# Six Pool operations dealt out over a chunk, a cast of the next batch's x on ACT, stores and loads at the chunk's end

## The chip, the cores and the metric

One core of a Trainium2 chip. The metric is the device time of one execution in microseconds; the median of several runs is compared. Engines: PE (matrix multiply), DVE (VectorE), ACT (ScalarE), POOL (GpSimd), SP (SyncE, which here only issues DMAs).

## What is computed

Two layers on x of shape 4 x 256 x 64 x 64 (batch, channels, 64 x 64 positions; n = 4096 positions per batch). Layer 0 is self-attention over the positions, with f as both query and key and x itself as value; layer 1 is a binarized 3 x 3 convolution with batch statistics and a residual.

```python
f = einsum('kc,bcn->bkn', w1, x) + b1                    # 16 rows
attention = softmax(einsum('bkn,bkm->bnm', f, f), axis=-1)
x = x + 0.1 * einsum('bcm,bnm->bcn', x, attention)       # layer 0
...
y = conv3x3(sign(x), alpha * sign(weights))              # layer 1
x = (y - mean) * rsqrt(var + 1e-5) * gamma + beta + x
```

## The kernel before

The attention works on chunks: `t` = 0 to 31, eight to a batch (`b, q = divmod(t, 8)`), each of 512 query positions. A chunk runs over the batch's 4096 keys in 16 groups `g` of two blocks of 128 keys. One loop over `(t, g)` is written out on every engine, and `n = 16 t + g` is a step; each engine has its own program in its own order and waits on semaphores for the others. Everything is done in a high and a low part, since TensorE rounds its fp32r operands: P (the exponentials of a group, 128 x 1024) is split into Ph (rounded) and Pl = P - Ph, and x^T is split into xh and xl.

In one step, for steady chunks:

- PE: two energy matmuls for group n+2 into `ee`, the first of two "scan" matmuls (they look 24 groups ahead for the row maxima and sums of the softmax, into two banks `sc`), then for each half `c` of the channels 12 matmuls that add into `accb`/`acct` (the two 64-row halves of the array work on the lower and the upper 64 keys of a block, so they run in pairs): first the eight with Ph, then the four with Pl. Behind the first 12 stands the second scan. That is 28 matmuls.
- ACT: the exponential P of group n+2 (line 429), two block sums (line 439, an exponential with an accumulator).
- DVE: the maximum of the first scan (line 510), Pl of group n+1 (line 520, `lower`), the maximum of the second scan. In the order of its queue, the second maximum stands behind Pl. ACT's block sum waits for the maximum, and a scan waits for the block sum of two scans before.
- POOL: Ph of group n+2 (line 637, `round_p`).

At the end of chunk t: `copy_bottom` (ACT, line 449) copies the lower accumulator to `tb`, one half of the channels in group 15 and the other in group 0 of the next chunk; `scale_top` (DVE, line 531) multiplies the upper one with R, the reciprocal softmax denominators broadcast to all partitions, into `tc`. PE's first matmuls of the next chunk wait for both. Then Pool's `add_x` finishes the chunk in three operations for each half c, 128 x 512 each: tb * R (line 643), + tc (line 646), + the residual x (line 649) into `xres`. In the kernel before all three of half 0 stand behind Pool's round of group 0 of the next chunk, and all three of half 1 behind that of group 1. `store_x2` writes the finished chunk to HBM, `load_res` loads the x of a later chunk into the same buffer (two buffers), `load_r` loads R; SP issues them in groups 4 and 5, where its queue waits for Pool's last addition.

In groups 8 and 9 of a chunk DVE finishes the softmax statistics of the next one (`row_max`, `row_sum`), with one small exponential on ACT in group 9 (line 477); SP sends them on as rows of the next chunk's energies (`shift_rows`, group 11), which PE needs at group 14. `energy_rows` (group 1) and `scan_rows` (group 9) copy rows of f for later chunks.

Work for the next batch is spread over a batch's chunks. In chunks q = 1 to 4, groups 5 and 12, PE projects a piece of f (plain fp32 matmuls), ACT copies it, DVE makes its high and low part. `lower_x` splits the next batch's x^T in eight pieces of 128 x 1024: `split_at` puts five into chunk q = 7 (groups 3, 6, 9, 12, 15) and three into chunk q = 0 of the batch itself (groups 2, 5, 8), 24 pieces in all; on Pool, a cast xh (line 628), then xl = x - xh (line 630). The pieces land in three buffers, and `load_xt` waits for an xl to free one.

In the last two chunks the rounding of P is done on ACT (`PA`), so Pool has no rounds there. The convolution follows behind a barrier; the diff doesn't touch it.

Of the kernel before, what the change touches and what calls it, by code (L numbers as in the profile page):

```python
# [10 lines left out]
ALU = mybir.AluOpType  # L11
# [6 lines left out]
CT = C // 128  # L18
# [7 lines left out]
CH = N // QC  # L26
NT = NB * CH
# [62 lines left out]
def attention(nc, x, xt, w1r, cols, wn, wt, rd, x2d, T0, shared):  # L90
# [5 lines left out]
    with ExitStack() as ctx:  # L96
# [113 lines left out]
        def _(sp):  # L210
# [72 lines left out]
            for t in range(-1, NT):  # L283
                b, q = divmod(t, CH)
                for g in range(G):
                    if g == 1 and 0 <= t + 1 < NT:
                        energy_rows(t + 1)
                    if t == -1 and g in (2, 4, 6, 8):
                        load_xt(XB + g // 2 - 1)
                    if t == 0 and g == 4:  # L290
                        load_xt(XG - 1)
                    if g == 4 and t >= 1:
                        store_x2(t - 1)
                    if g == 4 and t >= 0:
                        load_r(t)
                    if g == 5 and 0 <= t < NT - 1:
                        load_res(t + 1)
                    if g == 6 and t >= 0 and q < 4 and b < NB - 1:
                        for s in range(2):
                            load_piece((b + 1) * SL + q * 2 + s)  # L300
                    if g == 9 and t + 3 < NT:
                        scan_rows(t + 3)
                    if g == 11 and 0 <= t + 1 < NT:
                        shift_rows(t + 1)
                    if t >= 0 and q == CH - 1 and b < NB - 1:
                        if g == 0:
                            for m in range(XB):
                                load_xt((b + 1) * XG + m)
                        if g in (6, 8, 12, 14):
                            load_xt((b + 1) * XG + {6: 3, 8: 4, 12: 5, 14: 6}[g])  # L310
                    if t > 0 and q == 0 and g == 2:
                        load_xt(b * XG + XG - 1)
                    if t == NT - 3 and g == 13:
                        for c in range(CT):
                            sp.dma_start(xn[:, c, 0:TAPS * C], wt[c]).then_inc(w_in, 16)
                    if t == NT - 2 and g == 4:
                        sp.wait_ge(w_signed, CT)
                        for c in range(CT):
                            sp.dma_start(xn[:, c, 0:TAPS * C], wn[c]).then_inc(w_in, 16)
                    if t == NT - 2 and g == 15:  # L320
                        sp.wait_ge(al_done, CT)
                        sp.wait_ge(wk_done, 1)
                        sp.wait_ge(row_in, 64 * NT)
                        load_x2(sp, x2d, 0, xn, r0_in)
# [99 lines left out]
        def _(act):  # L424
# [34 lines left out]
            for t, g in steps:  # L459
# [17 lines left out]
                    nc.scalar.activation(wg[:], dd[:], ACT.Exp).then_inc(wg_done, 1)  # L477
                if projected(t, g) is not None:
                    copy_f(projected(t, g), ee)
                if t == NT - 2 and g in (0, 2):  # L480
                    c = g // 2
                    act.wait_ge(w_in, 16 * CT)
                    nc.scalar.activation(sw[c].rearrange("p t o -> p (t o)"), xn[:, c, 0:TAPS * C],
                                         ACT.Sign).then_inc(w_signed, 1)
# [7 lines left out]
        def _(dve):  # L492
# [94 lines left out]
            for t, g in steps:  # L587
# [14 lines left out]
                    block_max(2 * u + 1)  # L602
                if g == 8 and 0 <= t + 1 < NT:
                    row_max(t + 1)
                if g == 9 and 0 <= t + 1 < NT:
                    row_sum(t + 1)
                if projected(t, g) is not None:
                    make_t(projected(t, g))
# [10 lines left out]
        def _(pool):  # L619
            nc.gpsimd.memset(sr[:], 0.0).then_inc(fill_done, 1)  # L620

            def lower_x(m):
                k = slice(m % XG * 4, (m % XG + 1) * 4)
                pool.wait_ge(xt_in[m % XB], 16 * (m // XB + 1))
                if m >= XG:
                    b, r = divmod(m, XG)
                    pool.wait_ge(av_done, 2 * ((b * CH - 1) * G + 2 * r + 2))
                nc.gpsimd.tensor_copy(xh[:, k, :], landed[m % XB]).then_inc(xh_done, 1)
                pool.wait_ge(xh_done, m + 1)
                nc.gpsimd.tensor_tensor(xl[:, k, :], landed[m % XB], xh[:, k, :].bitcast(F32),  # L630
                                        ALU.subtract).then_inc(xl_done, 1)
# [1 line left out]
            def round_p(e):  # L633
# [2 lines left out]
                    pool.wait_ge(av_done, 2 * (e - RP + 1))  # L636
                nc.gpsimd.tensor_copy(Ph[:, e % RP, :], P[:, e % 2, :]).then_inc(ph_done, 1)  # L637

            def add_x(t, c):
                d = CT * t + c + 1  # L640
                pool.wait_ge(r_in, 16 * (t + 1))
                pool.wait_ge(bot_done, d)
                nc.gpsimd.tensor_tensor(tb[:, c, :], tb[:, c, :], R[:], ALU.mult).then_inc(scaled, 1)
                pool.wait_ge(scaled, d)
                pool.wait_ge(top_done, d)
                nc.gpsimd.tensor_tensor(tb[:, c, :], tb[:, c, :], tc[:, c, :], ALU.add).then_inc(joined, 1)
                pool.wait_ge(joined, d)
                pool.wait_ge(xres_in[t % 2], 16 * (t // 2 + 1))
                nc.gpsimd.tensor_tensor(xres[:, t % 2, c, :], tb[:, c, :], xres[:, t % 2, c, :],
                                        ALU.add).then_inc(x2_done, 1)  # L650
# [3 lines left out]
            for t, g in steps:  # L654
# [3 lines left out]
                    round_p(e)  # L658
                if 0 <= e < 4:
                    lower_x(4 + e)  # L660
                if g in (0, 1) and t >= 1:
                    add_x(t - 1, g)
                if split_at(t, g) is not None:
                    lower_x(split_at(t, g))
                if t == NT - 2 and g == 4:
# [3 lines left out]
                if t == NT - 1 and g in (8, 12):  # L669
                    k = g // 4 - 2  # L670
                    pool.wait_ge(signed, CT * (k + 1))
                    transform_unit(nc, pads[k], V[k], v_done)
            for c in range(CT):
                add_x(NT - 1, c)


# [267 lines left out]
```

## Time and profile before

| | us |
|---|---|
| median of 3 runs | 2233.4 (2232.89 to 2236.08) |
| the profiled execution's own time | 2246.53 |
| its span, first to last instruction | 2244.7 |
| attention: end of chunk 0 to end of chunk 29 on ACT | 157.4 to 1906.4 |
| last store of the attention issued by SP | 2021.1 |

The granted TensorE clock was 0.956 of full speed on average over the span. A row of a timeline gives start, duration, engine, line, operation and operands (out<-in), and in brackets how long the engine was idle just before and for whom it waited. A row of a window gives each engine's busy us in it. Matmul records overlap, so PE's busy time is no measure of its peak.

### The profile page before, as it was taken

What the parts mean: (1) busy time and instruction counts of PE and PEld (TensorE: products, weight loads), DVE (VectorE), ACT (ScalarE), POOL (GpSimd) and SP (SyncE); (2) the same over time, 40 slices, a digit from 0 to 9 for tenths busy, and PEclk for the clock granted to TensorE, in tenths of its full rate; (3) what the DMA queues carried; (4) which work ended last, traced back from release to release, by engine and by line L of the source; (5) the groups of instructions that cost most, each with busy time, mean ns of one, the idle gap of its engine ahead of it and who ended that gap; (6) DMA issues with size and microseconds to landing.
All of it is one profiled execution on the core that took longest, in us unless ns stands there. A gap on an engine that the chain in (4) does not pass through costs nothing. (4 is left out here: it accounts for less than half of the span.)

```text
span 2244.7 us, 40230 instructions
## 1 busy us (share of the span) xinstructions
PE 2034.6 (91%) x15232; PEld 1629.6 (73%) x15232; DVE 1668.0 (74%) x2199; ACT 1417.7 (63%) x2821; POOL 1193.3 (53%) x815
## 2 busy tenths in 40 slices
PE   5799999999899999999899999999999999989990
PEld 2387778887777877887688778887788877774440
DVE  4577777778877777778777777778777777756778
ACT  3576666666566666766666666666676667853326
POOL 2354454556755544557755445567655554265760
PEclk7699999999999999999999999999999999999995
DMA  4101110112211010012111100111000102316018
GB/s 157 46 5 47 47 47 27 28 28 75 73 47 28 26 45 28 28 57 66 54 47 47 47 26 28 28 58 51 27 29 28 28 28 69 104 52 234 0 36 338
DMA packets 54439, 127.06 MB, mean 57 GB/s; under 512 B 8432, under 2 KB 8688, under 8 KB 53744
## 3 DMA queue, kind: packets, MB, share of 16 engines
q1 hardware_dynamic: 54256, 124.61, 16.8%
q8 instruction: 116, 1.90, 0.4%
q14 instruction: 67, 0.55, 0.1%
HBM read 84.54 MB, written 33.62 MB: 53 GB/s over the span
## 5 line engine op out<-in xcount | busy, mean ns | idle before, releaser
L637 POOL CAST Ph<-P 128x1024 fp32r<-128x1024 f32 x480 | 644.5, 1347 | 835.2 <-ACT P L429 835.2
L439 ACT ACTIVATE sc<-sc,nb 128x512 f32<-128x512 f32 x1024 | 676.4, 661 | 559.6 <-DVE nb L510 559.3
L520 DVE TENSOR_TENSOR Pl<-P,Ph 128x1024 fp32r<-128x1024 f32 x512 | 756.4, 1477 | 158.5 <-POOL Ph L637 136.1
L510 DVE TENSOR_REDUCE nb<-sc 128x1 f32<-128x512 f32 x1024 | 690.0, 683 | 242.0 <-PE sc L349 241.4
L357 PE MATMUL acct<-Ph,xh 64*128 64x512 f32 x2048 | 827.4, 404 | 0.0
L357 PE MATMUL accb<-Ph,xh 64*128 64x512 f32 x2048 | 822.1, 401 | 0.0
L357 PE MATMUL accb<-Ph,xl 64*128 64x512 f32 x2048 | 811.9, 396 | 0.0
L357 PE MATMUL acct<-Ph,xl 64*128 64x512 f32 x2048 | 805.8, 393 | 0.0
L357 PE MATMUL accb<-Pl,xh 64*128 64x512 f32 x2048 | 649.2, 397 | 49.6 <-DVE Pl L520 49.6
L357 PE MATMUL acct<-Pl,xh 64*128 64x512 f32 x2048 | 651.1, 398 | 0.0
L429 ACT ACTIVATE P<-ee 128x1024 f32<-128x1024 f32 x512 | 524.8, 1025 | 86.8 <-PE ee L341 78.7
L349 PE MATMUL sc<-T,U 48*128 48x512 f32 x1024 | 437.0, 430 | 91.5 <-ACT sc L439 76.3
L357 PEld LDWEIGHTS accb<-Pl,xh 64*128 64x128 f32 x2048 | 377.7, 187 | 102.8 <-DVE Pl L520 81.5
L357 PEld LDWEIGHTS accb<-Ph,xh 64*128 64x128 f32 x2048 | 386.3, 189 | 50.5 <-issue 18.6
L357 PEld LDWEIGHTS accb<-Ph,xl 64*128 64x128 f32 x2048 | 387.0, 189 | 26.2
L357 PEld LDWEIGHTS acct<-Ph,xl 64*128 64x128 f32 x2048 | 385.1, 188 | 15.4
L357 PEld LDWEIGHTS acct<-Ph,xh 64*128 64x128 f32 x2048 | 382.7, 187 | 12.5
L357 PEld LDWEIGHTS acct<-Pl,xh 64*128 64x128 f32 x2048 | 376.6, 187 | 17.3
L341 PE MATMUL ee<-U,T 50*128 50x512 f32 x1024 | 332.7, 404 | 3.0 <-ACT Ph L434 2.0
L349 PEld LDWEIGHTS sc<-T,U 48*128 48x128 f32 x1024 | 195.1, 191 | 183.6 <-ACT sc L439 144.2
L439 ACT ACTIVATION_READ_ACCUMULATOR sc<-sc,nb 128x1 f32 x1024 | 204.3, 200 | 0.0
L341 PEld LDWEIGHTS ee<-U,T 50*128 50x128 f32 x1024 | 195.1, 191 | 12.6 <-ACT Ph L434 2.9
(104 smaller groups left out, 1422.9 us busy)
## 6 DMA issues: line engine op xcount, KB each, us to landing
wk<-xt SPq DMA_DIRECT2D x32, 512.0 KB, 4.0
xres<-x SPq DMA_DIRECT2D x32, 512.0 KB, 3.9
x<-xres SPq DMA_DIRECT2D x32, 512.0 KB, 3.0
R<-rd SPq DMA_DIRECT2D x32, 256.0 KB, 4.2
xn<-x SPq DMA_DIRECT2D x16, 512.0 KB, 11.7
xr<-x SPq DMA_DIRECT2D x16, 512.0 KB, 11.1
out<-xr SPq DMA_DIRECT2D x16, 512.0 KB, 3.4
An<-x SPq DMA_DIRECT2D x14, 512.0 KB, 5.5
```

Of the source, the lines that this page charges most:

```text
L341: return pe.matmul(ee[:, k * QC:(k + 1) * QC], T[b % 2][0:KS, m * 128:(m + 1) * 128], U[t % 2][0:KS, :], start=True, stop=True)
L349: pe.matmul(sc[v % 2][:], U[t % 2][S0:S0 + KE, i * 128:(i + 1) * 128], T[t // CH % 2][S0:S0 + KE, j * 512:(j + 1) * 512], start=True, stop ...
L357: return pe.matmul(to[:], w[rows, g * GM + k, c * 128:(c + 1) * 128], p[rows, s, k * QC:(k + 1) * QC], start=g == 0 and i == 0, stop=g == ...
L429: mm = nc.scalar.activation(P[:, e % 2, :], ee[:], ACT.Exp)
L439: nc.scalar.activation(sc[v % 2][:], sc[v % 2][:], ACT.Exp, bias=nb[:, t % 2, w:w + 1], accum_out=bsum[:, t % 2, w:w + 1]).then_inc(bsum_d ...
L510: nc.vector.tensor_reduce(nb[:, t % 2, w:w + 1], sc[v % 2][:], AX.X, ALU.max, negate=True).then_inc(nmax_done, 1)
L520: nc.vector.tensor_tensor(Pl[:, e % RP, :], P[:, e % 2, :], Ph[:, e % RP, :].bitcast(F32), ALU.subtract).then_inc(pl_done, 1)
L637: nc.gpsimd.tensor_copy(Ph[:, e % RP, :], P[:, e % 2, :]).then_inc(ph_done, 1)
```

## The change

- Pool's `add_x` is cut in three functions, `scale_bottom`, `join` and `add_x`. For half 0 of the finished chunk they stand behind the rounds of groups 1, 7 and 10 of the next chunk, for half 1 behind those of groups 4, 11 and 13. After the last chunk all six run in a row, as before.
- SP issues R's load in group 7 in place of 4, the store in group 14 in place of 4, the load of the residual in group 15 in place of 5.
- The cast xh of the 24 pieces of later batches is done on ACT, at the end of its step, behind the wait for the piece's load and for PE's last use of the old xh; Pool waits for it and does xl. The eight pieces of batch 0 stay on Pool.
- `row_sum` on DVE goes from group 9 to group 10.

```diff
--- before.py
+++ after.py
@@ -289,11 +289,11 @@
                         load_xt(XB + g // 2 - 1)
                     if t == 0 and g == 4:
                         load_xt(XG - 1)
-                    if g == 4 and t >= 1:
+                    if g == 7 and t >= 0:
+                        load_r(t)
+                    if g == 14 and t >= 1:
                         store_x2(t - 1)
-                    if g == 4 and t >= 0:
-                        load_r(t)
-                    if g == 5 and 0 <= t < NT - 1:
+                    if g == 15 and 0 <= t < NT - 1:
                         load_res(t + 1)
                     if g == 6 and t >= 0 and q < 4 and b < NB - 1:
                         for s in range(2):
@@ -477,6 +477,12 @@
                     nc.scalar.activation(wg[:], dd[:], ACT.Exp).then_inc(wg_done, 1)
                 if projected(t, g) is not None:
                     copy_f(projected(t, g), ee)
+                m = split_at(t, g)
+                if m is not None:
+                    b, k = divmod(m, XG)
+                    act.wait_ge(xt_in[m % XB], 16 * (m // XB + 1))
+                    act.wait_ge(av_done, 2 * ((b * CH - 1) * G + 2 * k + 2))
+                    nc.scalar.copy(xh[:, k * 4:(k + 1) * 4, :], landed[m % XB]).then_inc(xh_done, 1)
                 if t == NT - 2 and g in (0, 2):
                     c = g // 2
                     act.wait_ge(w_in, 16 * CT)
@@ -602,7 +608,7 @@
                     block_max(2 * u + 1)
                 if g == 8 and 0 <= t + 1 < NT:
                     row_max(t + 1)
-                if g == 9 and 0 <= t + 1 < NT:
+                if g == 10 and 0 <= t + 1 < NT:
                     row_sum(t + 1)
                 if projected(t, g) is not None:
                     make_t(projected(t, g))
@@ -621,11 +627,9 @@
 
             def lower_x(m):
                 k = slice(m % XG * 4, (m % XG + 1) * 4)
-                pool.wait_ge(xt_in[m % XB], 16 * (m // XB + 1))
-                if m >= XG:
-                    b, r = divmod(m, XG)
-                    pool.wait_ge(av_done, 2 * ((b * CH - 1) * G + 2 * r + 2))
-                nc.gpsimd.tensor_copy(xh[:, k, :], landed[m % XB]).then_inc(xh_done, 1)
+                if m < XG:
+                    pool.wait_ge(xt_in[m % XB], 16 * (m // XB + 1))
+                    nc.gpsimd.tensor_copy(xh[:, k, :], landed[m % XB]).then_inc(xh_done, 1)
                 pool.wait_ge(xh_done, m + 1)
                 nc.gpsimd.tensor_tensor(xl[:, k, :], landed[m % XB], xh[:, k, :].bitcast(F32),
                                         ALU.subtract).then_inc(xl_done, 1)
@@ -636,15 +640,18 @@
                     pool.wait_ge(av_done, 2 * (e - RP + 1))
                 nc.gpsimd.tensor_copy(Ph[:, e % RP, :], P[:, e % 2, :]).then_inc(ph_done, 1)
 
+            def scale_bottom(t, c):
+                pool.wait_ge(r_in, 16 * (t + 1))
+                pool.wait_ge(bot_done, CT * t + c + 1)
+                nc.gpsimd.tensor_tensor(tb[:, c, :], tb[:, c, :], R[:], ALU.mult).then_inc(scaled, 1)
+
+            def join(t, c):
+                pool.wait_ge(scaled, CT * t + c + 1)
+                pool.wait_ge(top_done, CT * t + c + 1)
+                nc.gpsimd.tensor_tensor(tb[:, c, :], tb[:, c, :], tc[:, c, :], ALU.add).then_inc(joined, 1)
+
             def add_x(t, c):
-                d = CT * t + c + 1
-                pool.wait_ge(r_in, 16 * (t + 1))
-                pool.wait_ge(bot_done, d)
-                nc.gpsimd.tensor_tensor(tb[:, c, :], tb[:, c, :], R[:], ALU.mult).then_inc(scaled, 1)
-                pool.wait_ge(scaled, d)
-                pool.wait_ge(top_done, d)
-                nc.gpsimd.tensor_tensor(tb[:, c, :], tb[:, c, :], tc[:, c, :], ALU.add).then_inc(joined, 1)
-                pool.wait_ge(joined, d)
+                pool.wait_ge(joined, CT * t + c + 1)
                 pool.wait_ge(xres_in[t % 2], 16 * (t // 2 + 1))
                 nc.gpsimd.tensor_tensor(xres[:, t % 2, c, :], tb[:, c, :], xres[:, t % 2, c, :],
                                         ALU.add).then_inc(x2_done, 1)
@@ -658,8 +665,13 @@
                     round_p(e)
                 if 0 <= e < 4:
                     lower_x(4 + e)
-                if g in (0, 1) and t >= 1:
-                    add_x(t - 1, g)
+                if t >= 1:
+                    if g in (1, 4):
+                        scale_bottom(t - 1, g // 4)
+                    if g in (7, 11):
+                        join(t - 1, g // 11)
+                    if g in (10, 13):
+                        add_x(t - 1, g // 13)
                 if split_at(t, g) is not None:
                     lower_x(split_at(t, g))
                 if t == NT - 2 and g == 4:
@@ -671,6 +683,8 @@
                     pool.wait_ge(signed, CT * (k + 1))
                     transform_unit(nc, pads[k], V[k], v_done)
             for c in range(CT):
+                scale_bottom(NT - 1, c)
+                join(NT - 1, c)
                 add_x(NT - 1, c)
 
 
```

## Rows read from the trace of the kernel before

**Rows 1.** The page, part 1: busy us, share of span, instructions by engine.

```profile
PE 2034.6 (91%) x15232; PEld 1629.6 (73%) x15232; DVE 1668.0 (74%) x2199; ACT 1417.7 (63%) x2821; POOL 1193.3 (53%) x815
```

**Rows 2.** Timeline of ACT, line 449: start us, us, engine, line, operation.

```profile
157.40 0.59 ACT L449 COPY tb<-accb 128x512 f32<-128x512 f32 x1
...
892.70 0.59 ACT L449 COPY tb<-accb 128x512 f32<-128x512 f32 x1
...
949.18 0.59 ACT L449 COPY tb<-accb 128x512 f32<-128x512 f32 x1
...
1007.36 0.59 ACT L449 COPY tb<-accb 128x512 f32<-128x512 f32 x1
...
1068.63 0.59 ACT L449 COPY tb<-accb 128x512 f32<-128x512 f32 x1
...
1132.82 0.59 ACT L449 COPY tb<-accb 128x512 f32<-128x512 f32 x1
...
1906.36 0.60 ACT L449 COPY tb<-accb 128x512 f32<-128x512 f32 x1
```

**Rows 3.** Timeline of ACT, line 429, one exponential per group, 694 to 722.

```profile
694.26 1.03 ACT L429 ACTIVATE P<-ee 128x1024 f32<-128x1024 f32 x1
...
699.81 1.03 ACT L429 ACTIVATE P<-ee 128x1024 f32<-128x1024 f32 x1 [1.37 <-PE ee L341]
...
703.01 1.03 ACT L429 ACTIVATE P<-ee 128x1024 f32<-128x1024 f32 x1 [0.18 <-PE ee L341]
...
706.25 1.03 ACT L429 ACTIVATE P<-ee 128x1024 f32<-128x1024 f32 x1 [0.15 <-PE ee L341]
...
713.03 1.02 ACT L429 ACTIVATE P<-ee 128x1024 f32<-128x1024 f32 x1
...
716.27 1.02 ACT L429 ACTIVATE P<-ee 128x1024 f32<-128x1024 f32 x1
...
722.12 1.01 ACT L429 ACTIVATE P<-ee 128x1024 f32<-128x1024 f32 x1
```

**Rows 4.** Timeline of POOL, 707 to 719 us.

```profile
707.34 1.54 POOL L637 CAST Ph<-P 128x1024 fp32r<-128x1024 f32 x1 [1.75 <-ACT P L429]
...
712.58 1.29 POOL L643 TENSOR_TENSOR tb<-tb,R 128x512 f32<-128x512 f32 x1
...
718.42 1.30 POOL L643 TENSOR_TENSOR tb<-tb,R 128x512 f32<-128x512 f32 x1
```

**Rows 5.** Timeline of DVE, line 520, in the same stretch.

```profile
706.76 1.22 DVE L520 TENSOR_TENSOR Pl<-P,Ph 128x1024 fp32r<-128x1024 f32 x1
...
713.35 1.61 DVE L520 TENSOR_TENSOR Pl<-P,Ph 128x1024 fp32r<-128x1024 f32 x1
...
718.50 2.30 DVE L520 TENSOR_TENSOR Pl<-P,Ph 128x1024 fp32r<-128x1024 f32 x1 [1.78 <-POOL Ph L637]
```

**Rows 6.** Timelines of ACT (first row) and PE, 705 to 721 us.

```profile
705.32 0.66 ACT L439 ACTIVATE sc<-sc,nb 128x512 f32<-128x512 f32 x1 [0.61 <-DVE nb L510]
...
707.36 0.40 PE L349 MATMUL sc<-T,U 48*128 48x512 f32 x1
...
720.86 0.49 PE L357 MATMUL accb<-Pl,xh 64*128 64x512 f32 x1 [0.63 <-DVE Pl L520]
```

**Rows 7.** Windows: us, busy PE, PEld, DVE, ACT, POOL, PEclk, DMA share, GB/s.

```profile
664.00:668.00 4.00, 3.32 (x22) 2.36 (x22) 2.59 (x4) 3.11 (x7) 1.04 (x1) 0.78 0.86 291
```

**Rows 8.** Timelines of POOL, DVE, ACT (line 429), 1037 to 1046 us.

```profile
1038.12 2.39 POOL L630 TENSOR_TENSOR xl<-wk,xh 128x1024 fp32r<-128x1024 f32 x1
...
1038.20 3.39 DVE L520 TENSOR_TENSOR Pl<-P,Ph 128x1024 fp32r<-128x1024 f32 x1
...
1037.63 1.03 ACT L429 ACTIVATE P<-ee 128x1024 f32<-128x1024 f32 x1
...
1045.23 1.03 ACT L429 ACTIVATE P<-ee 128x1024 f32<-128x1024 f32 x1
```

**Rows 9.** The page, part 6, DMA issues: count, KB each, us to landing.

```profile
x<-xres SPq DMA_DIRECT2D x32, 512.0 KB, 3.0
```

## The prediction

> **What bounds the kernel now.** First the page's busy shares [rows 1]: PE is busy 91% of the span, far ahead of DVE, ACT and Pool; but a share is an average, and PE records stay "busy" while they overlap, so I went on to how long a chunk takes. ACT copies the first half of the lower accumulator once per chunk, always at the same place, so the starts of these copies mark the ends of the chunks [rows 2]. From the end of chunk 0 (157.40) to the end of chunk 29 (1906.36) are 29 chunks of 16 groups: 1748.96 us. A quiet group takes 3.24 us, read from one exponential on ACT to the next (703.01 to 706.25) [rows 3]; in it PE has its 28 matmuls back to back, so this is PE's pace. 464 groups at that pace are 1503.4 us. The 24 groups with a projection of the next batch take 5.55 (694.26 to 699.81) [rows 3], 2.31 more each: 55.4 us, and that is PE work too. What is left, 1749.0 - 1503.4 - 55.4 = **190.2 us**, is PE waiting inside the chunks.
>
> Where does it sit? A chunk of 16 quiet groups would be 51.8. In rows 2 the plain chunk 13 takes 56.5 (4.7 over), plain chunk 14 58.2 (6.3 over), chunk 15, which splits x for the next batch, 61.3 (9.5 over), and chunk 16, which finishes that, 64.2 (12.4 over). Three pairs like the last two make 3 x 21.9 = 65.6; so the 23 plain ones hold 124.6, 5.4 each, between the two kinds shown. Inside a plain chunk the groups after Pool's six operations stretch: 716.27 to 722.12 is 5.85, against 3.24 just before [rows 3], and the next one is nearly as long. The reason is in the timelines of Pool, DVE and PE read side by side [rows 4 to 6]. Pool runs scale, join, add for one half behind one round, then again behind the next, so its next round comes late, DVE's subtraction Pl has no Ph to start with ("1.78 <-POOL Ph" at 718.50), and PE stands 0.63 before the matmuls with Pl at 720.86. The extra 1.6 us of about half the chunks goes with a dip of the granted clock, 0.78 of full speed right behind such a stall [rows 7], a mean over its levels of 2.4 and 1.2 GHz.
>
> **The price of one operation in one group.** Pool's operations and Pl never overlap in these rows. In a quiet group Pl runs 706.76 to 707.98, and the round that started at 707.34 ends at 708.88, 0.90 after Pl let go [rows 4, 5]. Where scale ran from 712.58 to 713.87, Pl, begun at 713.35, took 1.61; where scale ran from 718.42 to 719.72, Pl took 2.30, 1.08 after scale's end [rows 4, 5]. So in a group with one extra operation the two engines together need 1.22 + 0.90 + 1.29 = 3.41 us against 3.24. The operation follows the round at 708.88, ends at 710.17, and the next Pl, due at 706.76 + 3.24 = 710.00, is 0.17 late. Does PE feel that? Behind Pl on DVE stands the second maximum of the group, behind that on ACT its block sum, behind that on PE the scan that reuses the bank. The sum ends at 705.98 and that scan starts at 707.36 [rows 6]: at most 1.38 us to spare, less what the sum's accumulator read takes. A check of this: where Pool lowers a piece of x, the subtraction xl runs 1038.12 to 1040.51 and Pl waits for it 2.31 us [rows 8]; the two groups from 1037.63 to 1045.23 then take 7.60 in place of 6.48, 1.12 more, so 1.19 of the 2.31 was absorbed. I take 1.2. And the group 713.03 to 716.27, which has one scale behind its round, takes 3.24 already [rows 3].
>
> The Trainium skill, in "GPSIMD Engine Reference", section "Key points", says that Pool shares its SBUF interfaces with VectorE and contends with DVE instructions that have two SBUF inputs; Pl is one. It speaks against this change: dealing out doesn't make the operations smaller, and by it alone each of the 174 groups would run 3.41, a loss of 30 us of the gain; the trace agrees with the exclusion, and the 1.2 us to spare is what the rule leaves out.
>
> **Part by part.**
> *Six operations dealt out* over groups 1, 4, 7, 10, 11, 13. Five of them are 0.17 late, the one in group 11, behind group 10, 0.34; both are under 1.2, and a group without an operation has 3.24 - 2.12 = 1.1 to make it good. Cost 0. Gain: the whole stall of a plain chunk but the boundary. The boundary (706.25 to 713.03, two groups, 6.78 against 6.48 [rows 3]) keeps its 0.3: both accumulator copies on ACT and both scalings on DVE stay where they are. Without the stall there is nothing for the clock to dip behind.
> *row_sum from group 9 to 10.* It stood behind ACT's small exponential of the same group; now the exponential is a group old. Its own instructions on DVE mostly fit in DVE's idle time. The small excess it has now is inside the 4.7; I count it as gone.
> So 23 plain chunks: 124.6 - 23 x 0.3 = **117.7 us**.
> *High part of x on ACT.* Of 24 pieces Pool loses a cast and keeps xl (2.39 [rows 8]). ACT gains 24 copies; no row shows this one; the nearest is the exponential of the same shape from PSUM, 1.03 [rows 3], and nothing says that reading SBUF is free of a surcharge: I take 1.1, bounds 1.0 and 1.5. It stands behind the group's second block sum, and behind it stand the next exponential and two sums, which get 1.1 late and recover within a group, since ACT idles 0.61 before the second sum and 0.15 before the exponential of a quiet group [rows 3, 6]. But xl now waits for the copy, and the next round stands behind xl on Pool: round done at about 4.8 us after its usual place, Pl 1.35 late. Where the next group carries one of the six operations, that runs straight behind the late round, ahead of Pl: 1.35 + 1.29 = 2.6 late, 2.6 - 1.2 = 1.4 of PE. Chunks before a batch end lower in groups 3, 6, 9, 12, 15 with operations in 4, 7, 10, 13: 4 x 1.4, 0.3 for the fifth, about 1 for groups 10 and 11 with row_sum: 7.0. The first chunk of a batch lowers in 2, 5, 8 with a free group behind each: 3 x 0.3, and 1.4 for its boundary, where ACT carries the fifth copy and both accumulator copies: 2.3. So 3 x 9.3 = 27.9 of the 65.6 remain, a gain of **37.7**. Bounds: nothing remains (65.6) or each piece costs PE its xl and its copy, 24 x (2.39 + 1.1) = 84 (a loss of 18).
> *SP's queue.* R's load goes from group 4 to 7, behind the pieces of the next projection, and is wanted by DVE in group 15. The store goes from 4 to 14, past scan_rows and shift_rows, which no longer stand behind Pool's last addition; it now waits there for the addition of group 13. The load of the residual, at 15, waits for the store to land (3.0 [rows 9]), and holds up the energy rows of group 1 (wanted in 14) and, at a batch end, three loads of x (wanted by ACT in group 3, about 10 us after). Cover is a group or more everywhere: 0. If it goes, ACT's copy waits for a load with the exponentials behind it, at most 3 times.
> *Last two chunks.* Pool has no rounds there, so nothing paces it; the tail has the same six operations in the same order. 0.
>
> **Sum.** 117.7 + 37.7 = 155.4 us of the profiled execution of 2246.5 (span 2244.7): 2091.1. The median of the runs is 0.6% below the profiled one; times 2233.4/2246.5 this is **2079 us**.
>
> **Rivals.**
> (a) *The split gains nothing.* Pool-xl behind ACT's copy is a longer chain than cast and xl in one queue. At the upper bound, 84 in place of 27.9, +56: 2135. For it: three engines pass the piece on, and the six operations fall in neighbouring groups. Against: ACT has idle time and PE 1.2 to spare.
> (b) *The port leaks into every group.* If the operation goes ahead of Pl more often than I think, say 0.4 us of PE for each of 174 operations, +70: 2148. For: at 718.42 Pool went first though Pl was ready almost at once. Against: in the dealt-out order Pl is not ready until after the operation has run most of its length.
> (c) *Slower.* The port has no slack at all: every operation costs PE its own 1.29, 174 x 1.29 = 224 against the 155 it frees, some 2300 after the rest. It decides from 155/174 = 0.9 us for each operation on. Against: 713.03 to 716.27.
> (d) *It doesn't do what it says*: SP's new order makes R or the energy rows late, PE stands in group 14 or 15 of each chunk as long as it did in group 2, and the time stays near 2233. Against: a group of cover.
> (e) *Better*: nothing remains in the split chunks and at the boundary, all 190 goes: 2044.
>
> **How the numbers follow.** Forecast 0.62, own range 2055 to 2105; (a) 0.15, (b) 0.12, (c) 0.04, (d) 0.02, (e) 0.05. The range reaches to (a)'s bound and half way to (e): 2050 to 2135. About 0.2% is what a measurement of this kernel can tell from no change. Faster 0.94, same 0.02, slower 0.04.
>
> **What would show it.** Plain chunks of about 52.1 (56.8 with projections), no idle time of Pl behind Ph outside the split chunks, no clock under 1.00 in plain chunks; Pool's six operations at 1.3 each, one between two rounds; the first scaling ending just as the next Pl starts. In split chunks Pl of over 2 us or late by 2.6, about 59 and 54 us for the two. It is wrong if plain chunks stay over 53.5, if ACT waits for a load of x in front of its copy, or if PE waits on SP's rows in group 14.

## The result and the profile after

| | before | after |
|---|---|---|
| median of runs, us | 2234.2 (2232.9 to 2236.1) | 2105.7 (2103.5 to 2107.8) |
| profiled execution, us | 2246.5 | 2103.5 |

The ratio is 0.9424, 95% interval 0.9408 to 0.944: 128.5 us less. The forecast was 2079, range 2050 to 2135; the sign and the stated range held, what stalled the kernel was read rightly, and the size was 27 us too good: 2105.7 lies 0.7 above the forecast's own range of 2055 to 2105. The page of the changed kernel, span and busy shares (to be read beside rows 1):

```profile
span 2101.7 us, 40230 instructions
...
PE 1972.0 (94%) x15232; PEld 1644.2 (78%) x15232; DVE 1612.5 (77%) x2199; ACT 1448.7 (69%) x2845; POOL 1184.3 (56%) x791
```

PE runs the same 15232 matmuls in a span that is 143 us shorter; its share went from 91 to 94%. The ends of chunks, from ACT's copies at line 449 (as in rows 2: end of chunk 0, of 12 to 16, of 29):

```profile
156.70 0.59 ACT L449 COPY tb<-accb 128x512 f32<-128x512 f32 x1
...
833.68 0.59 ACT L449 COPY tb<-accb 128x512 f32<-128x512 f32 x1
...
885.79 0.59 ACT L449 COPY tb<-accb 128x512 f32<-128x512 f32 x1
...
938.08 0.59 ACT L449 COPY tb<-accb 128x512 f32<-128x512 f32 x1
...
996.48 0.59 ACT L449 COPY tb<-accb 128x512 f32<-128x512 f32 x1
...
1052.16 0.60 ACT L449 COPY tb<-accb 128x512 f32<-128x512 f32 x1
...
1762.47 0.60 ACT L449 COPY tb<-accb 128x512 f32<-128x512 f32 x1
```

29 chunks now take 1762.47 - 156.70 = 1605.8 us in place of 1749.0. Less the 1503.4 and 55.4 of PE's pace, **47.0 of the 190.2 us remain**. Plain chunk 13 takes 52.11 (56.5 before), chunk 14 52.29 (58.2), chunk 15 with five pieces of x 58.40 (61.3), chunk 16 with three 55.68 (64.2). The six split chunks of the run hold 31.9 us over pace, the 23 plain ones 15.1. The gap between the two profiled executions, 143.0, is the gap of these 29 chunks, 143.2: on balance nothing was won or lost elsewhere.

The granted clock changed with it. Windows of single chunks, the kernel before first (chunks 13 and 14), then the changed one (chunk 14); the number in front of the last two is the clock:

```profile
892.70:949.18 56.48, 53.53 (x450) 47.11 (x449) 43.70 (x60) 39.80 (x84) 30.97 (x23) 1.00 0.10 28
...
949.18:1007.36 58.18, 55.19 (x451) 47.83 (x450) 43.90 (x60) 39.89 (x86) 31.03 (x23) 0.97 0.17 54
...
885.79:938.08 52.29, 52.23 (x451) 50.00 (x449) 42.50 (x60) 40.28 (x85) 31.50 (x23) 1.00 0.09 30
```

Before, the 12 plain chunks of 4.5 to 4.8 us over pace all had 1.00, the 11 of 6.1 to 7.0 all had 0.97, and the six split ones had 0.95 to 0.97. In the changed kernel all 29 have 1.00.

How an operation hides, in the timelines of DVE, Pool and ACT (columns as in rows 3 to 5), chunk 13, group 1:

```profile
838.97 1.22 DVE L526 TENSOR_TENSOR Pl<-P,Ph 128x1024 fp32r<-128x1024 f32 x1
...
841.05 1.29 POOL L646 TENSOR_TENSOR tb<-tb,R 128x512 f32<-128x512 f32 x1
...
841.79 1.03 ACT L429 ACTIVATE P<-ee 128x1024 f32<-128x1024 f32 x1 [0.20 <-PE ee L341]
...
842.20 1.23 DVE L526 TENSOR_TENSOR Pl<-P,Ph 128x1024 fp32r<-128x1024 f32 x1
...
845.03 1.03 ACT L429 ACTIVATE P<-ee 128x1024 f32<-128x1024 f32 x1 [0.19 <-PE ee L341]
...
845.42 1.22 DVE L526 TENSOR_TENSOR Pl<-P,Ph 128x1024 fp32r<-128x1024 f32 x1
```

Scale runs 841.05 to 842.34; Pl starts at 842.20, 3.23 after the one before, and takes 1.23; the exponentials keep 3.24. Nothing is late, not even the 0.17 of the forecast. And in the list of waits (us in all, times, longest us):

```profile
POOL xl L634 <- ACT xh L485: 36.0, 24, 1.9
...
DVE Pl L526 <- POOL Ph L641: 27.6, 25, 2.1
```

Pl stood behind Pool's rounds 136 us before, 65 times; 27.6 are left, 25 times, about one for each split piece. The new row is Pool's wait for ACT's copy, 1.5 us for each of 24 pieces.

### The profile page after: what moved, and what is told of

It reads as the page before. It is cut to its first block and busy times, and to the rows that moved or that the text cites. A ratio compares the mean times of both kernels' runs of the same rounds, so it can differ in the third digit from the quotient of the medians.

```text
span 2101.7 us, 40230 instructions
## 1 busy us (share of the span) xinstructions
PE 1972.0 (94%) x15232; PEld 1644.2 (78%) x15232; DVE 1612.5 (77%) x2199; ACT 1448.7 (69%) x2845; POOL 1184.3 (56%) x791
## 5 line engine op out<-in xcount | busy, mean ns | idle before, releaser
L641 POOL CAST Ph<-P 128x1024 fp32r<-128x1024 f32 x480 | 673.9, 1405 | 677.4 <-ACT P L429 677.1
L357 PE MATMUL accb<-Ph,xh 64*128 64x512 f32 x2048 | 809.8, 395 | 1.5 <-ACT tb L449 1.3
L357 PE MATMUL acct<-Ph,xh 64*128 64x512 f32 x2048 | 809.5, 395 | 0.0
L357 PE MATMUL accb<-Ph,xl 64*128 64x512 f32 x2048 | 802.0, 392 | 0.0
L357 PE MATMUL acct<-Ph,xl 64*128 64x512 f32 x2048 | 797.5, 389 | 0.0
L526 DVE TENSOR_TENSOR Pl<-P,Ph 128x1024 fp32r<-128x1024 f32 x512 | 665.5, 1300 | 54.3 <-POOL Ph L641 27.6
L357 PE MATMUL acct<-Pl,xh 64*128 64x512 f32 x2048 | 637.9, 391 | 0.0
L357 PE MATMUL accb<-Pl,xh 64*128 64x512 f32 x2048 | 634.8, 389 | 2.0 <-DVE Pl L526 1.6
L349 PE MATMUL sc<-T,U 48*128 48x512 f32 x1024 | 429.1, 422 | 51.7 <-ACT sc L439 35.3
L357 PEld LDWEIGHTS accb<-Ph,xl 64*128 64x128 f32 x2048 | 381.8, 186 | 18.4
## 6 DMA issues: line engine op xcount, KB each, us to landing
xr<-x SPq DMA_DIRECT2D x16, 512.0 KB, 10.9
```

What stands on the lines that cost most here:

```text
L349: pe.matmul(sc[v % 2][:], U[t % 2][S0:S0 + KE, i * 128:(i + 1) * 128], T[t // CH % 2][S0:S0 + KE, j * 512:(j + 1) * 512], start=True, stop ...
L357: return pe.matmul(to[:], w[rows, g * GM + k, c * 128:(c + 1) * 128], p[rows, s, k * QC:(k + 1) * QC], start=g == 0 and i == 0, stop=g == ...
L526: nc.vector.tensor_tensor(Pl[:, e % RP, :], P[:, e % 2, :], Ph[:, e % RP, :].bitcast(F32), ALU.subtract).then_inc(pl_done, 1)
```

## The experiments

Each is told as an edit of the changed kernel unless it says otherwise. "Over pace" is a chunk's length less 51.84, and less 4.62 where it has two projections. The verdicts compare with the kernel before in the same group of runs; its median lay between 2234.2 and 2238.1 in the four groups, so a difference of a few us between runs of two groups means nothing.

**Before, once more (e0).** No edit.

> The kernel before, unchanged, profiled once more. Its first profiled execution took 2246.5 us, 13 us over the median of its runs, while that of the changed kernel lies on its median. Theory: the extra time of that one execution lies in dips of the granted clock behind the stalls (chunks of 6.3 us over PE's pace beside chunks of 4.7), which come and go: this execution has fewer such chunks than the 11 of 23 of the first, and takes some 2230 to 2240. Rival: the profile itself costs the kernel before 13 us, at the same places: 2246 again, with 11 such chunks.

2240.5 us, just beyond the theory's 2230 to 2240; 9 of its 23 plain chunks were of the long kind (6.1 to 6.5 over pace, chunk 29 7.1), the others at 4.5 to 5.0. They are in part other chunks than the 11 of the first execution, and again all nine had a clock of 0.97 and the others 1.00. So the long chunks come and go with the clock, as the theory has it, though fewer went than it said. The spread of the unprofiled runs says more: among 13 runs of the kernel before beside this one, the shortest took 2232.1 at a mean granted clock of 0.963 and the longest 2244.9 at 0.956. The changed kernel's four lie within 4.3 us at 0.968 to 0.969. The first profiled execution of before (2246.5 at 0.956) was one of the long ones.

**The cast back on Pool (e1).** `lower_x` as before, ACT's copy of the pieces taken out.

```diff
-                m = split_at(t, g)
...
-                    nc.scalar.copy(xh[:, k * 4:(k + 1) * 4, :], landed[m % XB]).then_inc(xh_done, 1)
...
-                if m < XG:
-                    pool.wait_ge(xt_in[m % XB], 16 * (m // XB + 1))
-                    nc.gpsimd.tensor_copy(xh[:, k, :], landed[m % XB]).then_inc(xh_done, 1)
+                pool.wait_ge(xt_in[m % XB], 16 * (m // XB + 1))
...
+                nc.gpsimd.tensor_copy(xh[:, k, :], landed[m % XB]).then_inc(xh_done, 1)
```

> The changed kernel with the cast xh of the 24 later pieces back on Pool, ahead of xl; the six operations stay dealt out. Theory of the prediction: Pool's cast of 1.04 us comes back into 24 groups whose slack is used up, about 1 us each, 20 to 27 us more than the changed kernel: 2126 to 2133. Rival, from the trace of the changed kernel: Pool stands idle 1.3 to 1.65 us for ACT's copy before each xl, longer than its own cast would take, so the move to ACT buys nothing: within 6 us of the changed kernel, 2100 to 2112, and the two split chunks as long as there, 6.5 and 4.1 us over PE's pace.

2106.3 us, ratio 0.9412 (0.9385 to 0.9439) against 0.9424: the same. The split chunks are 7.1 and 4.4 over pace, against 6.5 and 4.1. The prediction's theory falls; the move to ACT buys some 3 us of chunk time at most. The two ways side by side, first the changed kernel's first piece of chunk 15 (ACT, Pool, Pool, Pool, DVE):

```profile
952.64 1.04 ACT L485 CAST xh<-wk 128x1024 fp32r<-128x1024 f32 x1
...
953.76 3.08 POOL L634 TENSOR_TENSOR xl<-wk,xh 128x1024 fp32r<-128x1024 f32 x1 [1.53 <-ACT xh L485]
...
956.79 1.03 POOL L641 CAST Ph<-P 128x1024 fp32r<-128x1024 f32 x1
...
957.79 1.28 POOL L646 TENSOR_TENSOR tb<-tb,R 128x512 f32<-128x512 f32 x1
...
957.86 2.30 DVE L526 TENSOR_TENSOR Pl<-P,Ph 128x1024 fp32r<-128x1024 f32 x1 [1.13 <-POOL Ph L641]
```

then the same piece with Pool's cast:

```profile
952.37 1.04 POOL L628 CAST xh<-wk 128x1024 fp32r<-128x1024 f32 x1
...
953.49 2.39 POOL L630 TENSOR_TENSOR xl<-wk,xh 128x1024 fp32r<-128x1024 f32 x1
...
953.57 3.39 DVE L520 TENSOR_TENSOR Pl<-P,Ph 128x1024 fp32r<-128x1024 f32 x1
```

Pool would have been free for its own cast of 1.04 at 952.2; it waits 1.53 for ACT's, starts xl late, and Pl gets in ahead of it; xl's 3.08 contain that. Done at 956.84 here, at 955.88 there. With the cast on Pool, Pl of that group is the one that waits (3.39); with the cast on ACT, Pl of the next group does (it ends at 960.16). The price is nearly the same: shared over the 24 pieces, what the split chunks are over pace is 1.3 us a piece here (31.9) and 1.4 there (34.5).

**The cast on ACT alone (e6)**, in the kernel before (a diff of that kernel; ACT's lines as in the change).

```diff
+                    nc.scalar.copy(xh[:, k * 4:(k + 1) * 4, :], landed[m % XB]).then_inc(xh_done, 1)
...
+                if m < XG:
                     nc.gpsimd.tensor_copy(xh[:, k, :], landed[m % XB]).then_inc(xh_done, 1)
```

> The kernel before with nothing but the cast xh of the 24 later pieces on ACT; Pool's six operations stand two groups of three as before, and SP's order is that of before. Theory of the prediction: Pool is relieved of 24 casts, some 0.5 to 1 us each: 2210 to 2222. Rival: xl waits for ACT's copy and the gain is none, or a loss where Pool's queue then holds up the next round: 2228 to 2250.

2241.5 us, ratio 1.0014 (1.0000 to 1.0027): the rival. From either side the copy on ACT is worth nothing that the runs can tell. With e8 below, where row_sum's move gives nothing either, the gain is left to the dealing out, with SP's order as its condition. The split chunks, which went from 65.0 to 31.9 us over pace, have 34.5 with the cast on Pool (e1): they too gained because the six operations are no longer stacked in them, and their clock, 0.95 to 0.97 before, is 1.00.

**SP's order of before (e2)** in chunks q = 1 to 5.

```diff
-                    if g == 14 and t >= 1:
+                    old = 1 <= q <= 5
+                    if g == (4 if old else 14) and t >= 1:
                         store_x2(t - 1)
-                    if g == 7 and t >= 0:
+                    if g == (4 if old else 7) and t >= 0:
                         load_r(t)
-                    if g == 15 and 0 <= t < NT - 1:
+                    if g == (5 if old else 15) and 0 <= t < NT - 1:
                         load_res(t + 1)
```

> The changed kernel with SP's order of before (store and R's load in group 4, residual's load in group 5) in chunks q = 1 to 5 of each batch; the split chunks and the sixth keep the new order. Theory: SP's moves bring nothing themselves but are the condition for dealing out: the store waits in SP's queue for Pool's addition of group 13, and behind it stand R's load, scan_rows and shift_rows, whose rows PE wants in group 14. With the addition done about 1 us into group 14, 3 us for the store to land in front of the residual's load, and 5 us for the rows, PE stands some 8 to 12 us in each of 20 chunks: 2106 + 160 to 240 = 2265 to 2345, slower than the kernel before. Rival: the rows have cover enough and nothing changes, 2106 +- 5.

2368.3 us, ratio 1.0588 (1.0567 to 1.0609), 263 us over the changed kernel and slower than the one before: the theory, though beyond its 2265 to 2345. In the list of waits:

```profile
PE ee L342 <- DMA U<-rows_t: 218.1, 20, 12.8
```

and in that of SP's queue:

```profile
SPq L268 <- POOL xres L657: 1251.4, 31, 61.0
```

PE waits 10.9 us in each of the 20 chunks with the old order for the rows of the next chunk, which stand in SP's queue behind the store, which waits for Pool's last addition. Most of the other 45 us, which the theory had left out, go with the clock, which was 0.923 over this run and 0.969 over the changed kernel's. In a window right behind such a wait PE had 20 matmuls at half the full clock, the lower of its two levels (1.2 of 2.4 GHz); a window later in the chunk has 38 at 1.00:

```profile
878.00:882.00 4.00, 4.00 (x20) 3.39 (x22) 2.25 (x3) 1.69 (x3) 1.24 (x1) 0.50 0.12 31
...
894.00:898.00 4.00, 4.00 (x38) 3.65 (x36) 3.13 (x5) 3.18 (x7) 1.87 (x3) 1.00 0.00 0
```

So SP's moves are the condition for the rest. No run has them alone; but the list of waits of the kernel before has no wait of PE's energy matmuls for these rows, so there they had nothing to win.

**Row_sum's group without a Pool operation (e3).** The first addition of plain chunks goes from group 10 to 8.

```diff
-                    if g in (10, 13):
+                    if g in (10 if t % CH in (0, CH - 1) else 8, 13):
                         add_x(t - 1, g // 13)
```

> The changed kernel with the first residual addition of plain chunks in group 8 in place of 10, so that no Pool operation stands in the group of row_sum. Theory: what is left of the stall at groups 10 to 12 of a plain chunk (4.5 and 2.3 us in place of 6.5 together, 0.3 to 0.4 over) comes from a DVE instruction of four columns with two SBUF inputs in row_sum, which waits 1.1 us behind Pool's addition; without it the pair takes 6.5, 23 x 0.37 = 8 us less: 2097 +- 3. Rival: row_sum's own length on DVE makes it, whatever Pool does: 2105 +- 2, and the pair stays at 6.8.

2088.1 us, ratio 0.9332 (0.9305 to 0.9359): 17.6 us less than the changed kernel, twice what was expected. Ends of chunks 12 to 14:

```profile
824.12 0.59 ACT L449 COPY tb<-accb 128x512 f32<-128x512 f32 x1
...
875.85 0.59 ACT L449 COPY tb<-accb 128x512 f32<-128x512 f32 x1
...
927.61 0.59 ACT L449 COPY tb<-accb 128x512 f32<-128x512 f32 x1
```

Chunk 13 takes 51.73, PE's pace, and the 23 plain chunks together are 1 us under it where they were 15 over. The expected 0.37 a chunk fits the 11 plain chunks without projections, which gained 0.45 on average; the 12 with two projections gained 0.95. The cause, in the changed kernel's timelines of Pool and DVE (group 10 of chunk 13):

```profile
870.12 1.30 POOL L656 TENSOR_TENSOR xres<-tb,xres 128x512 f32<-128x512 f32 x1
...
870.19 1.25 DVE L561 TENSOR_TENSOR sr<-negm,sh 128x4 f32<-128x4 f32 x1
...
872.52 1.58 DVE L526 TENSOR_TENSOR Pl<-P,Ph 128x1024 fp32r<-128x1024 f32 x1
```

The DVE instruction of four columns takes 1.25 us: it ends with Pool's addition (871.42) and holds up the rest of row_sum, the next maximum, and Pl, which was due at 871.28. Over the run, in the groups by line of the changed kernel (busy us, mean ns):

```profile
L561 DVE TENSOR_TENSOR sr<-negm,sh 128x4 f32<-128x4 f32 x32 | 30.2, 944 | 0.0
```

and of the kernel before:

```profile
L555 DVE TENSOR_TENSOR sr<-negm,sh 128x4 f32<-128x4 f32 x32 | 5.9, 184 | 0.0
```

In the changed kernel it takes 1.25 in every plain chunk and 0.15 in the split ones; in this run it takes 0.15 in all 32.

**The second join in group 12 (e10)**, row_sum and the first addition both in 10 as in the changed kernel.

```diff
-                    if g in (7, 11):
+                    if g in (7, 11 if t % CH in (0, CH - 1) else 12):
                         join(t - 1, g // 11)
```

> The changed kernel with the second join of plain chunks in group 12 in place of 11; row_sum and the first addition both stay in 10, so two successive groups no longer carry a Pool operation each. Theory: the collision of row_sum with the addition of its own group makes the stall, whatever follows: 2102 to 2108. Rival, the one in the prediction's arithmetic (operations in groups 10 and 11 in a row use up the slack): 2086 to 2092, as e3.

2103.6 us, ratio 0.94 (0.9383 to 0.9417): the theory; the plain chunks stay 0.8 over pace (0.7 in the changed kernel). So it is the collision in one group, not two operations in a row.

**Row_sum back in group 9 (e8)**, the operations as in the changed kernel.

```diff
-                if g == 10 and 0 <= t + 1 < NT:
+                if g == 9 and 0 <= t + 1 < NT:
                     row_sum(t + 1)
```

> The changed kernel with row_sum back in group 9, where it waits for ACT's small exponential of the same group, and Pool's additions still in 10 and 13. Theory: in group 10 row_sum's small two-input instruction stands behind Pool's addition and costs a plain chunk 0.7 us; in group 9 it waits 1.0 us for ACT, which in the kernel before cost 0.37 a chunk. So the time falls by 23 x 0.3 = 8: 2095 to 2101. Rival 1: without the stall of before the wait is absorbed whole: 2086 to 2091, as e3. Rival 2: the wait costs as much as the collision: 2103 to 2108.

2105.4 us, ratio 0.9405 (0.9387 to 0.9424): rival 2. Plain chunks are 0.5 over pace, the split ones 7.5 and 4.6. The move of row_sum took away a wait for ACT and put a wait for Pool in its place; alone it is worth nothing.

**An operation in every group (e4).** On the kernel of e3, six more Pool operations in each plain chunk (half 1 of tb added to itself, so that the output of layer 0 is another).

```diff
+                    if t % CH not in (0, CH - 1) and g in (2, 3, 5, 6, 9, 12):
+                        extra(t - 1)
```

> The kernel of e3 (row_sum's group free of Pool's additions) with six more Pool operations of the same size in each of the 23 plain chunks, in groups 2, 3, 5, 6, 9 and 12, so that groups 1 to 9 and 11 to 13 all carry one (each adds half 1 of tb to itself, which changes the output of layer 0). Theory: the port is exclusive, 3.41 us of Pl, round and operation against 3.24; nine groups in a row are 9 x 0.17 = 1.5 us late, 1.2 of it absorbed, so 0.3 to 1.5 us a chunk over e3's 2088: 2094 to 2122. Rival 1: every operation costs PE its own 1.29, 23 x 6 x 1.29 = 178: 2266. Rival 2: nothing is paid at all, 2088 +- 3.

2088.8 us (2086.4 to 2090.6), ratio 0.9337 (0.9321 to 0.9354), with e3 at 0.9332: rival 2, nothing is paid that the runs can tell. In the two profiles the 23 plain chunks together are 5 us longer than in e3, 0.04 for each of the 138 operations. It is a weaker test than meant: with the same operand twice an operation took 1.04 us and not 1.29, which makes 1.22 + 0.90 + 1.04 = 3.16, under a group's 3.24. The kernel e7 below gives the other half.

**Pairs (e5).** On the kernel of e3, plain chunks with both scalings in group 3, both joins in 7, both additions in 13.

```diff
+                if t >= 1 and t % CH not in (0, CH - 1):
+                    for c in range(CT):
+                        if g == 3:
+                            scale_bottom(t - 1, c)
+                        if g == 7:
+                            join(t - 1, c)
+                        if g == 13:
+                            add_x(t - 1, c)
```

> The kernel of e3 with the six operations of plain chunks in three pairs: both scalings behind the round of group 3, both joins in 7, both additions in 13. Theory: a pair holds Pl back by 2 x 1.29 in place of 1.29, 1.46 us late against 1.2 to spare, 0.3 us of PE for each of 69 pairs, up to 1.1 where the next round is late as well: 2088 + 18 to 75 = 2106 to 2163. Rival: up to two operations hide as one does, 2088 +- 4.

2089.8 us, ratio 0.9344 (0.9329 to 0.936): the rival, a pair hides like one. The timelines of Pool and DVE show how:

```profile
840.05 3.52 POOL L646 TENSOR_TENSOR tb<-tb,R 128x512 f32<-128x512 f32 x2
...
841.19 1.23 DVE L526 TENSOR_TENSOR Pl<-P,Ph 128x1024 fp32r<-128x1024 f32 x1
...
843.51 1.04 POOL L641 CAST Ph<-P 128x1024 fp32r<-128x1024 f32 x1
...
844.59 1.22 DVE L526 TENSOR_TENSOR Pl<-P,Ph 128x1024 fp32r<-128x1024 f32 x1
```

The two scalings take 3.52 together, since Pl comes in at 841.19 and is done at 842.42: it waits 0.15 at most for the first, and the second waits for Pl. Only the next round is late (843.51), and the next Pl starts at 844.59, 3.40 behind the one before. The prediction let Pool's operation go ahead of a ready Pl; here the engine that was waiting goes next, so that the second operation waits and not Pl. The trace of the kernel before shows it too, behind the first scaling of rows 4 and the Pl of 713.35 in rows 5:

```profile
713.95 2.16 POOL L646 TENSOR_TENSOR tb<-tb,tc 128x512 f32<-128x512 f32 x1
```

Pl ends at 714.96, and this join of some 1.3 us ends at 716.11: it stood behind Pl. What hurt there was the length of the stack, which made Pool's next round late.

**Halves (e7).** On the kernel of e3: ACT's copy one group earlier, each xl in two halves of 128 x 512 in groups of their own, Pool's six operations of the split chunks set between them.

```diff
-            n = g + (G if q == 0 else 0) - 3
+            n = g + (G if q == 0 else 0) - 2
...
+        HALVES = (3, 5, 6, 8, 9, 12, 14, 15, 16, 18, 19, 21, 22, 24, 25, 28)
...
+            at = (1, 2, 4, 7, 11, 13) if q == CH - 1 else (1, 4, 7, 11, 13, 14) if q == 0 else (1, 4, 7, 8, 11, 13)
...
+                k = slice(m % XG * 4 + 2 * h, m % XG * 4 + 2 * h + 2)
...
+                ins = nc.gpsimd.tensor_tensor(xl[:, k, :], landed[m % XB][:, 2 * h:2 * h + 2, :],
```

> The kernel of e3 with xl done in two halves of 128 x 512, each in a group of its own without one of the six operations, ACT's copy in the group ahead of the first half, and Pool's six operations set into the groups that the halves leave free; groups of row_sum stay free. Theory: an xl of 2.4 to 3.1 us in one group makes Pl over 2 us late and costs PE 1.1 to 1.3; halves of 1.25 act like the six operations. The split chunks, 6.5 and 4.1 us over PE's pace in the changed kernel, come down to 1 to 2 each: 3 x 7.5 = 22 us less than e3: 2062 to 2074. Rival: with an operation in every group the port has no group left to recover in, and the split chunks keep half of it or more: 2077 to 2088.

**2062.4 us**, ratio 0.9219 (0.9204 to 0.9235): the fastest version, 43 us under the changed kernel. Ends of chunks 13 to 16:

```profile
867.95 0.59 ACT L469 COPY tb<-accb 128x512 f32<-128x512 f32 x1
...
919.71 0.59 ACT L469 COPY tb<-accb 128x512 f32<-128x512 f32 x1
...
973.44 0.59 ACT L469 COPY tb<-accb 128x512 f32<-128x512 f32 x1
...
1025.53 0.59 ACT L469 COPY tb<-accb 128x512 f32<-128x512 f32 x1
```

Chunk 15 takes 53.73 in place of 58.40, chunk 16 52.09 in place of 55.68: 1.9 and 0.3 over pace. Both have an operation of 1.29 in 14 of their 16 groups. From chunk 15 (DVE and Pool):

```profile
928.46 1.22 DVE L546 TENSOR_TENSOR Pl<-P,Ph 128x1024 fp32r<-128x1024 f32 x1
...
930.55 1.29 POOL L673 TENSOR_TENSOR tb<-tb,R 128x512 f32<-128x512 f32 x1
...
931.73 1.22 DVE L546 TENSOR_TENSOR Pl<-P,Ph 128x1024 fp32r<-128x1024 f32 x1
...
934.03 1.28 POOL L659 TENSOR_TENSOR xl<-wk,xh 128x512 fp32r<-128x512 f32 x1
...
935.00 1.39 DVE L546 TENSOR_TENSOR Pl<-P,Ph 128x1024 fp32r<-128x1024 f32 x1
...
937.26 1.29 POOL L678 TENSOR_TENSOR tb<-tb,tc 128x512 f32<-128x512 f32 x1
...
938.26 1.36 DVE L546 TENSOR_TENSOR Pl<-P,Ph 128x1024 fp32r<-128x1024 f32 x1
```

From 928.46 to 938.26 Pl starts every 3.27 us with an operation behind every round, and its own time grows from 1.22 to 1.36, so its ends are 3.31 apart: 0.07 a group late, not 0.17. Over a whole chunk of this kind, chunk 16 pays 0.3 in all. Chunk 15 pays 1.9; which of its groups pay that is not taken apart here.

**Whole pieces (e9)** in the kernel of e7: xl in one instruction at the place of its first half, copy and operations as there.

```diff
+                if h == 0:
+                    k = slice(m % XG * 4, m % XG * 4 + 4)
...
+                    nc.gpsimd.tensor_tensor(xl[:, k, :], landed[m % XB], xh[:, k, :].bitcast(F32),
```

> The kernel of e7 with each xl in one piece of 128 x 1024 again, at the place of its first half; ACT's copy stays a group ahead, so that Pool has no copy to wait for. Theory: the size of xl is what costs, Pl stands 2.3 us behind it with 1.2 to spare, 1.1 for each of 24 pieces: 2062 + 15 to 26 = 2077 to 2088. Rival: the copy a group ahead and the free groups are what e7 gained: 2062 to 2068.

2083.9 us, ratio 0.9315 (0.9299 to 0.9332): the theory. The split chunks are back at 4.8 and 4.0 over pace. So of the 25.7 us between e3 and e7, 21.5 go with the length of one Pool instruction; 4.2 are left for the copy a group ahead and the free groups.

## Why the prediction was right, and where its terms were off

*What bounds, and where the stall sits.* Right. The 190 us over PE's pace were Pool's stacks, and dealt out they went: 143 of them. PE's pace as the floor is shown by e3, whose plain chunks lie on it. The signs came too: plain chunks of 52.1 and 52.3, no clock under 1.00 in them, 58.4 and 55.7 for the two split ones (about 59 and 54 forecast).

*Six operations at no cost.* Right in size, wrong in the reasoning behind it. The 0.17 a group isn't paid at all: in the rows above a Pl that starts 0.14 before the operation's end takes its usual 1.23, so the first 0.15 us of its row or so seem to need nothing of Pool's (an estimate from these rows). Rival (b) rested on Pool going ahead of a ready Pl; e5 shows the waiting engine next. Rival (c) is refuted by e4 and e7. The rule of the Trainium skill ("GPSIMD Engine Reference", "Key points"), that Pool contends for SBUF with DVE instructions that have two SBUF inputs, was borne out all the same, where I didn't apply it: to the small instruction in row_sum, which has two SBUF inputs too and took 1.25 us behind Pool's addition.

*The boundary's 0.3 and row_sum "counted as gone".* Here the plain chunks' term was mis-sized. I left them 0.3 each, 6.9 in all, for the boundary, and they kept 0.66, 15.1. The boundary costs nothing: in e3 it is unchanged and the chunks are at pace; its two exponentials are only shifted against PE. Nearly all of it was row_sum: the step failed at "its own instructions on DVE mostly fit in DVE's idle time", which weighed their length and not what their operands need. This took 8 us off the gain.

*The split.* Forecast 27.9 left, measured 31.9: the sum was close, the parts were not. The chunks before a batch end have 6.5 left (7.0 forecast), the first ones of a batch 4.1 (2.3 forecast). For the former the picture was right: Pl, due 3.24 after the one of 953.38, starts 1.24 late at 957.86 and ends 2.3 late (1.35 and 2.6 forecast). For the latter I gave 0.3 to a piece with a free group behind it, and that failed: the late round is followed at once by the next one, and Pl, which stands behind that too, takes 2.03, as here in chunk 16:

```profile
1013.14 2.03 DVE L526 TENSOR_TENSOR Pl<-P,Ph 128x1024 fp32r<-128x1024 f32 x1 [0.72 <-POOL Ph L641]
```

And the forecast put the gain down partly to ACT's copy, which e1 and e6 show to be worth nothing. This took 4 us off the gain. Three slips in the working change little: the round behind a piece ends some 2.4 us after its usual place (957.82 for 955.46), not 4.8; 4 x 1.4 + 0.3 + 1 is 6.9, not 7.0, and the six split chunks of before hold 65.0, not three times the first pair's 21.9.

These two make the 12 us between 2091 forecast and 2103.5 measured for a profiled execution.

*From the profiled execution to the median.* The other 14 us. I scaled by 2233.4/2246.5, as if the profile stretched everything. What made that execution long belongs to the kernel before alone: 11 of its plain chunks ran at a clock of 0.97 and are 1.6 us longer, and its runs spread over 13 us with the granted clock. That the clock falls behind the stalls was in my own rows [rows 7]; the changed kernel has no chunk under 1.00, and its profiled execution lies on its median (2103.5, 2105.7). The right way was to take the saving against a run at the median's clock: the 11 long chunks' extra 1.6 us is a saving that the median run has only in part. How many long chunks an unprofiled run has can't be seen, so this is argued from clock and time of the runs, not shown chunk by chunk.

*SP's queue.* Right: no wait of PE for its rows, and e2 gives the price of the other order.

*Last two chunks.* No visible change of the whole.

Rival (a) holds as a statement on the copy, and failed as a price: 2135 asked for the pieces to become dearer than before, and with the six operations gone from their groups they became cheaper.

## What to carry to other kernels

An engine that does its occasional work in one stack can stall the engine that bounds, even where it is busy for half the time only, as Pool was with three operations behind each of two rounds. Deal the stack out over the due instructions (one by one and in pairs hid equally well here), and cut the long ones in halves (21 us here) before moving work to another engine (0 us). Move with it whatever stands in an in-order queue behind its last step, here the store (263 us where it was left). And when two engines exclude each other, look also for the smallest instruction that falls under the exclusion: one of four columns cost this kernel 17 us, the six dealt-out ones of 512 columns nothing that the runs can tell.

## What the runs showed of the hardware

- A DVE instruction of 128 x 4 with two SBUF inputs took 1.25 us behind a Pool operation, 0.15 in all 32 chunks of e3, where no Pool operation stands in its group of the plain chunks.
- Pool and Pl took turns: with two Pool operations queued and Pl waiting, Pl ran between them (e5: 3.52 us for the two, 1.23 of it Pl's).
- A Pool addition of 128 x 512 with the same operand twice took 1.04 us, with two different ones 1.29.
- Plain chunks of the same work took 4.5 to 5.0 us over pace at a granted clock of 1.00 and 6.1 to 7.1 at 0.97 (two profiles of the kernel before). In e2, behind waits of PE of some 11 us, a window had 0.50.
- Runs of the kernel before spread over 2232 to 2245 us with mean granted clocks of 0.963 to 0.956; the four of the changed kernel lie within 4.3 us.
